# Products with V of two key tiles in every second step of layer-1 attention

## The edit

The products with V of two key tiles are issued together, in the steps with odd `v`, for the tiles two and three steps back. The table of auxiliary jobs is laid out anew: each step with even `v` has one of the long jobs, and the short ones (transpositions MT, XT, PTR) stand in steps with odd `v`. The first halves of the two output projections come at (3, 1), as before, and (7, 3), one step later; the second half of PJA moves to (0, 0) of the next time. The layer norm on ScalarE moves from pair 3 to pair 2.

```diff
+    BURST = 2
...
-    AUX = [(0, 2, "SUM3", -1), (0, 3, "VB0", 0), (1, 0, "MT1", 0), (1, 1, "VB1", 0), (1, 3, "VB2", 0),
-           (2, 1, "VB3", 0), (2, 2, "SUM0", 0), (2, 3, "MT2", 0), (3, 2, "PJB", -1), (4, 1, "PTR", -1),
-           (4, 2, "SUM1", 0), (4, 3, "MT3", 0), (5, 0, "XT", 2), (5, 1, "VA0", 1), (5, 2, "Q", 2), (5, 3, "VA1", 1),
-           (6, 0, "K", 2), (6, 1, "VA2", 1), (6, 2, "SUM2", 0), (6, 3, "MT0", 1), (7, 1, "VA3", 1), (7, 3, "PJA", 0)]
+    AUX = [(0, 0, "PJA", -1), (0, 2, "SUM3", -1), (1, 0, "VB0", 0), (1, 1, "MT1", 0), (1, 2, "VB1", 0), (2, 0, "VB2", 0),
+           (2, 2, "SUM0", 0), (2, 3, "MT2", 0), (3, 0, "VB3", 0), (3, 2, "PJB", -1), (3, 3, "XT", 2), (4, 0, "Q", 2),
+           (4, 1, "PTR", -1), (4, 2, "SUM1", 0), (4, 3, "MT3", 0), (5, 0, "VA0", 1), (5, 2, "K", 2), (6, 0, "VA1", 1),
+           (6, 2, "SUM2", 0), (6, 3, "MT0", 1), (7, 0, "VA2", 1), (7, 2, "VA3", 1)]
...
-                            if p == 3 and 0 <= time + 2 < B:
+                            if p == 2 and 0 <= time + 2 < B:
                                 layernorm(time + 2, v)
...
-                            if (p, v) == (7, 2) and 0 <= time < B:
+                            if (p, v) == (7, 3) and 0 <= time < B:
                                 pe.wait_ge(aux_free, aux_turn[("PJA", time)])
                                 project(time, (0, 1), "PJA")
                             for name, b in aux_at(time, p, v):
                                 aux(name, b)
-                            n = TT * (PAIRS * time + p) + v - 2
-                            if 0 <= n < TT * SLOTS:
-                                values(n)
+                            if v % BURST == 1:
+                                last = TT * (PAIRS * time + p) + v - 2
+                                for n in range(last - BURST + 1, last + 1):
+                                    if 0 <= n < TT * SLOTS:
+                                        values(n)
```

## What the kernel has to compute

```python
cp = leaky_relu(einsum('btd,cd->btc', representations, Wc) + bc)
q = cp[..., :128].reshape(B, T, H, 8)
k = cp[..., 128:256].reshape(B, T, H, 8)
v = cp[..., 256:].reshape(B, T, H, 64)
scores = einsum('bqhd,bkhd->bhqk', q, k) / SCALE
attn = softmax(scores, axis=-1)
out = einsum('bhqk,bkhd->bqhd', attn, v).reshape(B, T, 1024)
proj = leaky_relu(einsum('btv,dv->btd', out, Wo) + bo)
return representations + proj
```

## The kernel as it stood

| | before |
|---|---|
| time, median of 3 | 1689.0 us (1688.07 to 1689.01) |
| the profiled execution's own time | 1688.16 us |
| its span | 1686.4 us |
| TensorE busy | 1298.9 us (77%) |
| VectorE busy | 903.5 us (54%) |
| ScalarE busy | 774.7 us (46%) |
| GpSimd busy | 807.1 us (48%) |
| products with V, line 1163 | 276.6 us in 1024 records of 619 ns |
| scores, line 1138 | 107.4 us in 512 records of 388 ns |
| products for the maxima, line 1149 | 106.0 us in 512 records of 394 ns |

### Its profile

The page is one execution under the profiler, slowest core; times in us unless marked ns, Lnnn a source line. Parts: engine busy times, 40 slices in busy tenths (PEclk is TensorE's granted clock), DMA queues, the critical chain, the costliest instruction groups (busy, mean ns, idle before and its releaser), DMA issues. The chain is left out here.

```text
span 1686.4 us, 24626 instructions
## 1 busy us (share of the span) xinstructions
PE 1298.9 (77%) x8170; PEld 595.0 (35%) x8202; DVE 903.5 (54%) x1562; ACT 774.7 (46%) x1507; POOL 807.1 (48%) x861
## 2 busy tenths in 40 slices
PE   3788898887408951899999999999999750068882
PEld 1334444443407840222222222222222240058882
DVE  3767776773502226777777777767776051012223
ACT  1476766665103331366656565666555320023331
POOL 4233333332073431367676666767666505734442
PEclk9999999998558975799999999999999855589997
DMA  4333333320044752213031314131310104136776
GB/s 110 58 97 96 96 93 87 85 52 2 1 135 130 209 157 56 57 28 84 27 84 28 83 28 84 38 85 45 66 28 28 40 1 124 50 110 189 195 196 181
DMA packets 144571, 140.85 MB, mean 84 GB/s; under 512 B 24112, under 2 KB 118768, under 8 KB 141392
## 3 DMA queue, kind: packets, MB, share of 16 engines
q1 hardware_dynamic: 129440, 120.89, 29.2%
q0 software_dynamic: 7104, 14.66, 2.5%
q10 hardware_dynamic: 7920, 3.93, 0.9%
HBM read 98.17 MB, written 40.47 MB: 82 GB/s over the span
## 5 line engine op out<-in xcount | busy, mean ns | idle before, releaser
L876 POOL TENSOR_TENSOR A_prob_sums<-A_probs 128x1024 f32<-128x1024 f32 x128 | 301.9, 2359 | 188.7 <-ACT A_probs L1041 165.5
L932 DVE TENSOR_REDUCE A_neg_max<-A_work 128x2 f32<-128x1024 f32 x256 | 311.9, 1221 | 123.3 <-PE A_work L1149 121.9
L1041 ACT ACTIVATE A_probs<-A_scores 128x512 f32<-128x512 f32 x512 | 277.7, 596 | 180.7 <-PE A_scores L1138 176.7
L1163 PE MATMUL A_o<-A_probs,A_v 128*64 128x512 f32 x1024 | 276.6, 619 | 2.4 <-ACT A_ctxT L1050 2.4
L1673 ACT ACTIVATE F_hT<-F_hp,F_w 128x256 f32<-128x256 f32 x252 | 105.2, 470 | 302.9 <-PE F_hp L1641 301.5
L422 ACT ACTIVATE A_probs<-A_scores 128x512 f32<-128x512 f32 (+1 forms) x384 | 179.6, 521 | 76.3 <-PE A_scores L497 76.2
L1733 POOL DMA_INDIRECT results<-F_ys,F_xs x126 | 121.3, 962 | 166.0 <-DVE F_ys L1696 145.0
L1630 PE MATMUL F_tp<-identf,F_xs 128*128 128x128 f32 x126 | 26.8, 298 | 175.3 <-DMA F_xs<-x_slots 175.2
L1149 PE MATMUL A_work<-k_stack,q_stack 48*128 48x512 bf16 x512 | 106.0, 394 | 35.5 <-DMA k_stack<-qk_scratch 30.3
L1641 PE MATMUL F_hp<-F_xsT,F_w 128*128 128x256 f32 x504 | 124.3, 391 | 0.0
L1651 PEld LDWEIGHTS F_yp<-F_w,F_hT 128*128 128x128 f32 x1008 | 122.6, 192 | 3.3
(11 more groups left out here) (211 smaller groups left out, 1972.1 us busy)
## 6 DMA issues: line engine op xcount, KB each, us to landing
A_recip<-A_recips SPq DMA_DIRECT2D x64, 256.0 KB, 4.0
F_w<-in_L_ffn_w SPq DMA_DIRECT2D x63, 258.0 KB, 3.5
F_w<-in_L_ffn_w SPq DMA_DIRECT2D x63, 256.0 KB, 3.5
qk_scratch<-A_qk_parts SPq DMA_DIRECT2D x64, 192.0 KB, 3.1
k_stack<-qk_scratch SPq DMA_DIRECT2D x192, 64.0 KB
x_slots<-zero SPq DMA_DIRECT2D x16, 520.0 KB, 3.6
F_xs<-x_slots SPq DMA_DIRECT2D x63, 130.0 KB, 3.4
q_stack<-qk_scratch SPq DMA_DIRECT2D x32, 192.0 KB
```

The costliest lines, as they stand in the source:

```text
L876: pool.tensor_tensor(PS[:, s % 3, c], PT[:, n % RING], PT[:, n % RING + 1], ALU.add)\
L932: dve.tensor_reduce(M[:, g % 2, v, 2 * i:2 * i + 2], WORK[:, m % 2], AX.X, ALU.max, negate=True).then_inc(w_free, 1)
L1041: act.activation(PT[:, n % RING, half, :], S[:, half, :], ACT.Exp, scale=scale).then_inc(exp_done, 1)
L1163: i = pe.matmul(O[DV * half:DV * half + DV, :], V[:, kt, at:at + DV], PT[:, n % RING, half, :], start=(kt == 0), stop=(kt == TT - 1))
```

## Measured

New time over old: 1.0114, so slower.

| | before | after |
|---|---|---|
| time, median of 4 | 1689.01 us (1688.07 to 1690.59) | 1707.99 us (1705.27 to 1712.47) |
| ratio, 95% interval | | 1.0114 (1.009 to 1.0138) |
| span of the profiled execution | 1686.4 us | 1707.3 us |
| TensorE busy, whole span | 1298.9 us | 1288.0 us |
| products with V, busy | 276.6 us | 249.7 us |

A forecast was written before the change was run, and what follows sets the result against it. The prediction took TensorE to set the time, busy 79.63 of 80 us in layer-1 attention. It summed 1689 - 20 (turns) + 8 (waits in shortened steps) - 3 (waits that disappear) = 1674 us, range 1664 to 1688.

The forecast's parts named there:

- VectorE keeps enough slack: In layer-1 attention, VectorE has 59.39 us of work in 80, so no time was added for it.
- The gain: On TensorE, two key tiles' products with V in one run save one 0.16 us turn: 128 turns, 20 us.
- the 0.85 us of streaming in a group: Estimated streaming of a four-record products-with-V group on TensorE, from 0.23 us per 512 columns; the group takes 1.01 us.
- ScalarE's part: Waits for exponentials, at v = 2 also behind the copy of O, in steps without products: 0.1 us each, 8 us.
- 80 short steps: Steps without products with V whose job is short, some 10 of 16: scores, maxima and one long job, 1.59 us.
- The rival named in the prediction: Scores-exponentials-scores chain, VectorE's reductions behind, holds 80 steps 0.4 us each: 32 us against 20, about 1701 us; slower 0.12.
- The 3 us forecast for waits that disappear: Today's waits in steps with no job at all disappear, taking some 3 us off the time.

## Looking back

### Why the prediction was wrong

The prediction was 1674 us, faster; the kernel took 1708.0 us, ratio 1.0114.

**The main cause of the slowdown** is the handover of the one auxiliary PSUM bank. The change puts a short job (mostly a transposition) into the step right behind a long one (a projection or sums) with no products with V between them, and TensorE then waits for VectorE to empty the bank: 26.6 us in a window of 460 us where it was 3.7 before, or 4.8 us in each sequence of 83.25 us. With the short jobs issued between the two key tiles' products, and nothing else altered, these waits fell to 1.7 us and the kernel took 1682.5 us, a ratio of 0.995 (0.9924 to 0.9976) to the kernel before.

**The step that failed** is the sentence "VectorE keeps enough slack". It was read from the average, 59.39 us of work in 80. What counted was when VectorE gets to one operation. The long job's end and the next job on the same bank were 1.55 us apart (scores, maxima and one key tile's products), and became 0.54 us apart. In that time the bank has to be emptied, which takes VectorE 0.68 us by itself, with a reduction for the row maxima of 1.2 us before it, and at times before that the leaky ReLU on a tile of V (the leaky step). Behind the queries and the projection ScalarE and VectorE work on the bank one after the other, and these waits, 0.9 to 1.0 us each, did not shrink when VectorE emptied the bank ahead of its reduction; that kernel took 1705.4 us, 1.0082 of the kernel before. The prediction weighed the exponentials and the score banks as things to be handed over, and did not name the auxiliary bank.

**The gain was sized rightly.** A pair of key tiles costs 1.87 us in place of 2 x 1.01, so 0.15 us per pair, against 0.16 forecast; 128 pairs make 19 us against 20. The working is weaker than its result: the 0.85 us of streaming in a group do not follow from the 0.23 us named as their source (four of those are 0.92), but the second group in a run does add 1.87 - 1.01 = 0.86 us. This gain is in the measured time, and the waits are larger: per sequence 4.8 - 2.4 = 2.4 us, where 2.57 were measured between the starts of the same matmul.

The Trainium skill, "TensorEngine Tiling (Array Packing)", section "Key Properties", says that changing the tiling mode drains TensorE. The 0.15 us by which eight records in a row undercut two groups of four agrees with that; whether a drain is the whole of it no run here shows.

**ScalarE's part was about as large as forecast, but lay elsewhere.** Forecast were 0.1 us in each of 80 short steps, 8 us. In the traced sequence the steps that have no job and follow a job of 1.05 us show 0.04 to 0.15 us more between maxima and the next group, about 0.5 us per sequence or 4 us in all. Another 4.8 us, in six waits of the scores for the exponentials, fell in the last sequence alone, where TensorE has no products for the maxima left and the steps are shorter still; that sequence took 60.36 us in place of 54.91. The rival named in the prediction, the chain from scores over exponentials back to scores in all 80 short steps, at 1701 us, thus had the direction, and its mechanism shows in the last sequence; it is not what made the kernel slower, since in the window of 460 us, ahead of the last sequence, the scores waited 0.6 us for ScalarE and the auxiliary jobs 26.6 us for VectorE. The 3 us forecast for waits that disappear were not measured apart.

**What the table of jobs does by itself.** With the new table and one key tile's products per step the kernel took 1709.3 us, so the table alone costs as much as the whole change. There the jobs are as far apart as before, and the cause is another one: the leaky step on V falls into GpSimd's add and takes 2.24 us on average instead of 1.13. Without the leaky step that kernel took 1686.7 us, and its waits for VectorE fell from 20.9 to 3.7 us in the window. The change with both key tiles together has this too, as the smaller part of its waits: without the leaky step they were 18.0 of 26.6 us. So of the 4.8 us of waits per sequence 3.2 stay without the leaky step, by the short distance (with the reduction, and the two-engine emptying), and 1.6 are added by its being held. The two do not simply add up: with the short jobs issued between the products the leaky step was as long as in the change, 1.80 us, and the waits were 1.7 us all the same. In the time of the whole kernel it weighs more than in the window: by the ratios to the kernel before, leaving it out gives back 16 us (1.0114 to 1.0019) and moving the short jobs 28 (1.0114 to 0.995).

**What stays open.** Of what leaving out the leaky step gave back, 9.0 us lie in the first part of the layer, which was not taken apart. The kernel before was not run without the leaky step, so what the step costs there is not known. Whether pairing the products everywhere but in the last sequence would keep the gain without the 4.8 us of waits for ScalarE there was not tried.

### What to carry to other kernels

When a group of matmuls is taken out from between two jobs that share a PSUM bank, look at what else that group did: it was the time in which the bank was emptied. For each single-buffered bank, compare the distance between the end of one use and the start of the next with the emptying engine's whole queue in that stretch, not with its busy share. A matmul group that is worth 0.15 us when moved can still be the best thing to keep between the two uses; here the products of two key tiles were kept together in the steps with nothing else to do, and split around a job in the others, which gave 1682.5 us, 0.5% less than the kernel before. Look at the last pass of such a loop by itself too: work that fills the steps of the others may be missing there.

### What the runs showed of the hardware

VectorE's leaky step (leaky ReLU on a tile of V) reads V twice from SBUF and writes it back, and where it begins while an add of GpSimd is running it ends only after that add: 128x512 took 0.68 us when free and up to 2.88 us when it began 0.06 us after an add of 2.38 us, ending about 0.55 us after it, and 128x16 took 0.17 us when free or 1.52 us, ending 0.03 us after the add. Where the leaky step began about 0.1 us before an add, in the trace of the change, it took 0.68 us and the add 2.76 to 2.80 us in place of 2.36. VectorE's bias add on the same 128x512, whose one input is in PSUM, was 0.67 to 0.69 us in all 64 cases of the trace without the leaky step. So 32 times fewer columns made the step only a quarter shorter on average, 1.36 us in place of 1.82; giving it another place among VectorE's operations was not tried.

The Trainium skill, "SBUF — State Buffer", section "Who interferes with whom", says that a VectorE instruction with two SBUF inputs contends with a GpSimd instruction that reads SBUF, that what they share is an exclusive lock, and that the order of issue decides which one blocks. The trace agrees: the leaky step ended 0.03 us (16 columns) and 0.55 us (512 columns) after the add that it met.
